# Who scales W, in which order squares and weight pieces come, and how the query halves are made, in a one-core vision tower

## The diff under test

W's eight blocks are scaled by VectorE (even ones) and ScalarE (odd ones) in turn, where VectorE had done two and ScalarE six. Squares are put ahead of weight pieces in ScalarE's order, and two pieces move from GpSimd to VectorE. In SyncE's list the loads of pieces 9 to 11 stand behind tile 3, and the fill of blank rows stands behind pieces 12 to 15. The angles are carried in turns of a circle (the 1/2pi goes into the norm's factor), which needs two operations where four and an absolute value stood. VectorE makes the two halves of the queries once, in `qhl`, and ScalarE copies them to their four places.

```diff
@@ loads
             load_pieces(0, 5)
             load_x(2)
-            load_pieces(5, 12)
+            load_pieces(5, 9)
             load_x(3)
+            load_pieces(9, 12)
             load_x(4)
+            load_pieces(12, 16)
             sp.wait_ge(pool_consts, 1)
...
             sp.dma_start(out[NTOK:NTOK + SPARE, :], blank[0:SPARE, 0:D]).then_inc(blank_out, 16)
-            load_pieces(12, 16)
+            load_pieces(16, 20)
             sp.wait_ge(blank_out, 32)
...
-            load_pieces(16, 44)
+            load_pieces(20, 44)
@@ GpSimd
-    POOL_PIECES = 42
+    POOL_PIECES = 40
+            pool.wait_ge(gw_ready, NW // 2)
             square_adds(0)
@@ ScalarE
-                cosine(gr + 1, in_group(gr, n * Q, n * Q, TOK), in_group(gr, 0, n * Q, TOK))
-                sc.wait_ge(q_ready, gr + 1)
-                high = qab[0:TOK, 1, t0:t1].rearrange("p t h r d -> p (t h) r d")[:, :, 0:2, :]
-                a.copy(high, spread(qx[0:TOK, t0:t1, :, 0:DK].rearrange("p t h d -> p (t h) d").rearrange("p h (o d) -> p h o d", o=1), 2, 2)).then_inc(side_ready, 1)
+                sc.wait_ge(angle_ready, gr + 2)
+                a.activation(in_group(gr, n * Q, n * Q, TOK), in_group(gr, 0, n * Q, TOK), ACT.Sin,
+                             bias=halfpi[0:TOK, 0:1], scale=-FULL_TURN).then_inc(cos_ready, 1)
+                sc.wait_ge(halves_ready, gr + 1)
+                both = qhl[0:TOK, 0:n].rearrange("p t h l d -> p (t h) l d")
+                one, two = (qab[0:TOK, side, t0:t1].rearrange("p t h r d -> p (t h) r d") for side in range(2))
+                a.copy(one.rearrange("p h (o l) d -> p h o (l d)", o=2),
+                       spread(both.rearrange("p h (o l) d -> p h o (l d)", o=1), 2, 2))
+                for l in range(2):
+                    last = a.copy(two[:, :, 2 * l:2 * l + 2, :], spread(both[:, :, l:l + 1, :], 2, 2))
+                last.then_inc(qab_ready, n)
...
-            squares(0, 0, 2)
-            for j in range(VEC_GAINS, NW):
+            for j in range(1, NW, 2):
                 scaled(j)
-                squares(0, j, j + 1)
+                squares(0, j // 2, j // 2 + 1)
             sc.wait_ge(tok_done, 1)
             a.copy(c1_row, ps[ONE_Q:TOKX, emb_at(0):emb_at(0) + D]).then_inc(c1_ready, 1)
-            squares(1, 0, 3)
-            for j in range(3, NG):
+            squares(0, NW // 2, NW)
+            squares(1, 0, 4)
+            for j in range(4, NG):
+                high_parts(j - 4, j - 3)
                 squares(1, j, j + 1)
-                high_parts(j - 3, j - 2)
-            cosine(0, ctheta[0:TOK, :], ps[0:TOK, 4 * BANK:4 * BANK + Q])
-            for j in range(NG):
+            high_parts(4, 5)
...
+            squares(2, 0, 4)
+            for j in range(4, NG):
+                high_parts(1 + j, 2 + j)
                 squares(2, j, j + 1)
-                if j < 7:
-                    high_parts(5 + j, 6 + j)
-            squares(3, 0, 3)
+            squares(3, 0, 2)
+            high_parts(9, 10)
+            squares(3, 2, 3)
             cosine_of(0)
-            high_parts(12, 13)
-            squares(3, 3, 5)
-            high_parts(13, 14)
-            squares(3, 5, 7)
-            high_parts(14, 15)
-            squares(3, 7, NG)
+            squares(3, 3, NG)
+            high_parts(10, 13)
             squares(4, 0, 2)
             table(1, ACT.Exp)
-            high_parts(15, 16)
+            high_parts(13, 14)
             squares(4, 2, 3)
-            high_parts(16, 17)
+            high_parts(14, 15)
             turned(0)
...
@@ VectorE
-            gains(1)
+            gains(2)
...
-            for j in range(NW):
-                if j >= VEC_GAINS:
-                    dve.wait_ge(w_in[j], 16)
+            gains(4)
+            bias_sum(0)
+            gains(6)
+            for j in range(1, NW):
+                dve.wait_ge(w_in[j], 16)
                 bias_sum(j)
...
-                link(normalize(g, lambda t: angles[:, (t - t0) * Q:(t - t0 + 1) * Q], lambda t: h0[0:TOK, t, :]))
-                reduce_angle((turned, angles), turns[0:TOK, 0:n * Q])
+                link(normalize(g, lambda t: angles[:, (t - t0) * Q:(t - t0 + 1) * Q], lambda t: h0[0:TOK, t, :], 0.5 / math.pi))
+
+                whole = turns[0:TOK, 0:n * Q]
+                link(v.tensor_scalar(whole, angles, 0.25, MAGIC, ALU.add, ALU.add))
+                v.scalar_tensor_tensor(angles, whole, MAGIC, angles, ALU.subtract, ALU.subtract).then_inc(angle_ready, 1)
...
+                high, low = (qhl[0:TOK, 0:n, :, l, :].rearrange("p t h d -> p (t h) d") for l in range(2))
+                qs = angles.rearrange("p (h d) -> p h d", d=DK)
...
+                link(v.tensor_copy(high, qs))
+                v.tensor_tensor(low, qs, high, ALU.subtract).then_inc(halves_ready, 1)
                 v.tensor_copy(qx[0:TOK, t0:t1, :, 0:DK], q.rearrange("p t (h d) -> p t h d", d=DK)).then_inc(q_ready, 1)
-
-                qs = spread(angles.rearrange("p (h o d) -> p h o d", o=1, d=DK), 2, 2)
-                one, two = (qab[0:TOK, side, t0:t1].rearrange("p t h r d -> p (t h) r d") for side in range(2))
-                link(v.tensor_copy(one[:, :, 0:4:2, :], qs))
-                v.tensor_tensor(one[:, :, 1:4:2, :], qs, one[:, :, 0:4:2, :], ALU.subtract)
-                dve.wait_ge(side_ready, g + 1)
-                v.tensor_tensor(two[:, :, 2:4, :], qs, two[:, :, 0:2, :], ALU.subtract).then_inc(qab_ready, n)
@@ TensorE
-                        if t == 0 and k // KC < VEC_GAINS:
-                            pe.wait_ge(gw_ready, k // KC + 1)
-                        elif t == 0:
-                            pe.wait_ge(gw_scaled, k // KC + 1 - VEC_GAINS)
+                        if t == 0:
+                            pe.wait_ge(gw_scaled if k // KC % 2 else gw_ready, k // KC // 2 + 1)
```

More of the change, by code:

```diff
@@ L64, in vit_tower @@
     MAGIC = 1.5 * 2.0 ** 23
+    FULL_TURN = 6.283185
     TWO_PI_A = 6.28125
@@ L71, in vit_tower @@
     PB = 4
-    POOL_PIECES = 42
-    VEC_GAINS = 2
+    POOL_PIECES = 40
     X1 = 2
@@ L208, in vit_tower @@
         oT = sb("oT", [Q, 3, TOK])
+        qhl = sb("qhl", [P, 2, HEADS, 2, DK], f16)
         xs = sb("xs", [P, TILES, 2, ROW])
@@ L327, in vit_tower @@
         q_ready = sem("q_ready")
-        side_ready = sem("side_ready")
+        halves_ready = sem("halves_ready")
         qab_ready = sem("qab_ready")
@@ L561, in _ @@
                     g.iota(xs[:, t, k, ROW - 2:ROW - 1].bitcast(i32), pattern=[[0, 1]], base=t * TOK, channel_multiplier=1)
-            rests(14, 34)
+            rests(14, 32)
             low_parts(0)
-            rests(34, 37)
+            rests(32, 35)
             low_parts(1)
-            rests(37, 39)
+            rests(35, 37)
             low_parts(2)
-            rests(39, POOL_PIECES)
+            rests(37, POOL_PIECES)
             pool.wait_ge(hot_ready, 1)
@@ L697, in high_parts @@
                     a.copy(hi_w[:, to:to + PW], stage[:, n % STAGES, :]).then_inc(hi_done, 1)
[L699 to L704, removed]
             def cosine_of(gr):
@@ L772, in _ @@
             table(0, ACT.Square)
-            squares(0, 0, 2)
-            for j in range(VEC_GAINS, NW):
+            for j in range(1, NW, 2):
                 scaled(j)
-                squares(0, j, j + 1)
+                squares(0, j // 2, j // 2 + 1)
             sc.wait_ge(tok_done, 1)
             a.copy(c1_row, ps[ONE_Q:TOKX, emb_at(0):emb_at(0) + D]).then_inc(c1_ready, 1)
-            squares(1, 0, 3)
-            for j in range(3, NG):
+            squares(0, NW // 2, NW)
+            squares(1, 0, 4)
+            for j in range(4, NG):
+                high_parts(j - 4, j - 3)
                 squares(1, j, j + 1)
-                high_parts(j - 3, j - 2)
-            cosine(0, ctheta[0:TOK, :], ps[0:TOK, 4 * BANK:4 * BANK + Q])
-            for j in range(NG):
+            high_parts(4, 5)
+            turn = ps[0:TOK, 4 * BANK:4 * BANK + Q]
+            sc.wait_ge(angle_ready, 1)
+            a.activation(turn, turn, ACT.Abs).then_inc(abs_done, 1)
+            sc.wait_ge(abs_done, 1)
+            a.activation(ctheta[0:TOK, :], turn, ACT.Sin, bias=halfpi[0:TOK, 0:1], scale=-1.0).then_inc(cos_ready, 1)
+            squares(2, 0, 4)
+            for j in range(4, NG):
+                high_parts(1 + j, 2 + j)
                 squares(2, j, j + 1)
-                if j < 7:
-                    high_parts(5 + j, 6 + j)
-            squares(3, 0, 3)
+            squares(3, 0, 2)
+            high_parts(9, 10)
+            squares(3, 2, 3)
             cosine_of(0)
-            high_parts(12, 13)
-            squares(3, 3, 5)
-            high_parts(13, 14)
-            squares(3, 5, 7)
-            high_parts(14, 15)
-            squares(3, 7, NG)
+            squares(3, 3, NG)
+            high_parts(10, 13)
             squares(4, 0, 2)
             table(1, ACT.Exp)
-            high_parts(15, 16)
+            high_parts(13, 14)
```

(81 more changed lines are left out.)

## What the kernel has to compute

```python
patches = ...                                   # (64*9, 4096): 576 tokens, padded to 5 tiles of 117
y = _layernorm(patches, ln1_g, ln1_b)
y = jnp.einsum('bnd,dk->bnk', y, W_proj) + b_proj        # 4096 -> 192
h = _layernorm(y, ln2_g, ln2_b)

xs = layernorm(h)[..., :96]
q = jnp.cos(xs) * jnp.cos(theta)                # 12 heads of 8
scores = q q^T / sqrt(8), inside each image of 9 tokens
h = h + (softmax(scores) @ q) @ W_combine.T

xf = layernorm(h)
logits = xf @ router_w.T                        # 8 experts, the best 2
out = sum over e of (silu(xf @ Wg[e].T) * (xf @ Wu[e].T)) @ Wd[e].T * w_e
return h + out
```

## Baseline

| | before |
|---|---|
| median of 3 runs | 240.34 us (235.64 to 241.19) |
| profiled execution | 238.83 us, span 237.0 us |
| mean granted TensorE clock | 0.873 of full speed |
| TensorE matmul, busy | 201.8 us (85%) |
| VectorE / ScalarE / GpSimd, busy | 141.9 / 136.9 / 133.0 us |
| ScalarE waiting for staged weights, 0 to 130 us | 13.8 us in 2 waits, the longest 10.1 |
| TensorE waiting for VectorE's squares | 6.3 us, one wait |

### Its profile

The page is one execution under the profiler, slowest core; times in us unless marked ns, Lnnn a source line. Parts: engine busy times, 40 slices in busy tenths (PEclk is TensorE's granted clock), DMA queues, the critical chain, the costliest instruction groups (busy, mean ns, idle before and its releaser), DMA issues.

```text
span 237.0 us, 4618 instructions
## 1 busy us (share of the span) xinstructions
PE 201.8 (85%) x1433; PEld 163.9 (69%) x1433; DVE 141.9 (60%) x490; ACT 136.9 (58%) x322; POOL 133.0 (56%) x186
## 2 busy tenths in 40 slices
PE   0888999989089996988875999999999999999960
PEld 0666999889089995977754476677767776667740
DVE  1994378970469648747377487778865545544430
ACT  0797379830786849755564777666654454444430
POOL 7166094995454697647489885766522243322222
PEclk9999999999959887555555599999999999999995
DMA  5999999399930057554458544787341112223221
GB/s 174 340 372 324 276 421 402 159 298 264 256 116 4 0 147 221 142 156 122 134 168 225 157 121 125 169 208 172 59 107 19 17 19 39 42 39 44 23 26 17
DMA packets 20384, 36.29 MB, mean 153 GB/s; under 512 B 3817, under 2 KB 10249, under 8 KB 19977
## 3 DMA queue, kind: packets, MB, share of 16 engines
q1 hardware_dynamic: 17417, 33.24, 46.0%
q0 software_dynamic: 2944, 2.76, 7.9%
HBM read 31.63 MB, written 4.36 MB: 152 GB/s over the span
## 4 chain that ended last, share of the span: by engine, by line
PE 63%; DMA 13%; ACT 7%; SPq 5%; POOL 4%; issue 4%; DVE 2%; POOLq 1%; ACTq 0%; DVEq 0%
DMA stage<-w_exp 8%; PE ps L1271 8%; PE ps L1225 6%; PE ps L1413 5%; PE ps L1418 5%; PE ps L1415 5%; PE ps L1417 5%; PE ps L1414 5%; PE ps L1425 4%; POOL h L534 4%; PE ps L1382 3%; PE ps L1439 3%; PE ps L1441 3%; PE ps L1440 3%; DMA experts<-x_t 3%
## 5 line engine op out<-in xcount | busy, mean ns | idle before, releaser
L1225 PE MATMUL ps<-experts 128*117 128x193 f32 (+1 forms) x320 | 60.7, 347 | 9.5 <-DVE experts L962 6.4
L1225 PEld LDWEIGHTS ps<-experts 128*117 128x117 f32 (+1 forms) x320 | 55.7, 192 | 12.3 <-DMA experts<-x_t 8.3
L413 POOL TENSOR_TENSOR experts<-stage,experts 128x528 bf16<-128x528 f32 x42 | 49.0, 1194 | 19.1 <-ACT experts L697 19.1
L697 ACT CAST experts<-stage 128x528 f16<-128x528 f32 x64 | 39.1, 630 | 13.8 <-DMA stage<-w_exp 13.8
L1166 DVE TENSOR_TENSOR shared<-shared,ps 128x256 f32<-128x256 f32 x48 | 20.2, 420 | 36.4 <-ACT shared L852 36.4
L852 ACT ACTIVATE shared<-ps 128x256 f32<-128x256 f32 x48 | 18.4, 383 | 30.6 <-PE ps L1418 30.4
L643 POOL DMA_INDIRECT out<-shared x8 | 12.4, 1544 | 29.8 <-ACT shared L877 27.1
L534 POOL TENSOR_TENSOR experts<-experts 128x468 f32<-128x468 f32 x14 | 16.4, 1174 | 17.3 <-ACT experts L681 17.2
L1439 PE MATMUL ps<-experts,shared 128*128 128x192 f16 (+1 forms) x96 | 23.6, 246 | 1.6 <-DVE shared L1171 1.6
L643 POOL DMA_INDIRECT out<-shared,slot_row x8 | 13.0, 1625 | 20.3 <-ACT shared L877 20.3
L681 ACT ACTIVATE experts<-experts 128x468 f32<-128x468 f32 x39 | 22.3, 588 | 3.4 <-DMA experts<-x_t 1.6
(11 more groups left out here) (234 smaller groups left out, 386.0 us busy)
## 6 DMA issues: line engine op xcount, KB each, us to landing
stage<-w_exp SPq DMA_DIRECT2D x64, 264.0 KB, 3.1
experts<-x_t SPq DMA_DIRECT2D x3, 1888.0 KB, 9.4
experts<-w_proj SPq DMA_DIRECT2D x8, 384.0 KB, 6.6
experts<-x_t SPq DMA_DIRECT2D x8, 236.0 KB, 6.9
experts<-x_t SPq DMA_DIRECT2D x2, 944.0 KB, 5.7
slot_x<-experts SPq DMA_DIRECT2D x1, 1032.0 KB, 12.3
shared<-slot_x SPq DMA_DIRECT2D x8, 129.0 KB, 2.2
out<-h SPq DMA_DIRECT2D x1, 351.0 KB
```

What stands on the lines that cost most here:

```text
L413: ops.tensor_tensor(lo_w[:, to + EW:to + EW + PW], stage[:, n % STAGES, :], hi_w[:, to:to + PW], ALU.subtract).then_inc(split_pool if on_p ...
L697: a.copy(hi_w[:, to:to + PW], stage[:, n % STAGES, :]).then_inc(hi_done, 1)
L1225: last = mm(dst, xbuf[:, t % 2, k, 0:m], gw[:, k, :], start=k == 0, stop=k == KT - 1)
```

## On the chip

Change in run time: -4.8%.

| | before | changed |
|---|---|---|
| median of 10 runs | 239.68 us (235.64 to 242.82) | 229.71 us (224.83 to 233.13) |
| ratio | | 0.9523, 95% interval 0.9351 to 0.9695 |
| profiled execution | 238.83 us, span 237.0 us | 230.02 us, span 227.8 us |
| granted TensorE clock, whole span | 0.873 | 0.883 |
| first turn of rows for the experts | 128.23 us | 118.71 us |

The kernel takes 10.0 us less. The ratio is taken from runs near the fastest of each kernel and leaves the others out, so it need not equal the ratio of the medians. In the traces the first turn of rows (the transposes of the experts' first rows, where the expert stage begins) comes 9.52 us earlier, and the span is 9.2 us shorter (237.0 - 227.8): the gain lies ahead of that stage, which gives 0.3 us back.

The account below looks back on a forecast made before the run. The bound was taken to be TensorE's wait in mid-embedding for tile 3's late squares. Terms 6.3 + 1 + 1 + 0.7 = 9 us off 240.3 us gave 231.3 us, range 227 to 236.

Parts of the forecast that it names:

- the main term: Embedding stage, behind tile 3: TensorE's 6.34 us idle wait for that tile's squares goes, nearly all on the path; 6.3 us.
- the scaling: Scaling of W, tile 0: six gaps of ScalarE's pacing are about 2 us; tile 2 waits for its load, so 1 us.
- the clock: Last 32 matmuls of tile 4, 7.16 us against 5.51 for tile 1's, may run at the higher clock; 0.7 us.
- the angles: Shorter angle arithmetic saves VectorE under 1 us per tile pair, copies cost ScalarE about as much; beside TensorE's path, 0.
- the wait only moves: Counter-case: ScalarE's weight pieces and query copies arrive late between scores of tiles 0 to 3; kernel takes 238 us.
- Four squares of tile 2 in a row: Before tile 3's square sum: GpSimd's additions start earlier and remove most of the 1.42 us wait; 1 us.

## Afterwards

### Why the prediction was right, and where its terms were not

The forecast was 231.3 us, 227 to 236; the change took the kernel from 239.68 to 229.71 us. The direction, the size and the main term were right. Of the small terms the scaling gave nothing that the traces show, the clock gave more than was put down and elsewhere, and the angles, set to zero, are not zero. That the total of 9 us comes so near the 9.72 us up to the first scores is in part luck, as terms that were off by about 1 us one way and 1.5 us the other cancel in it.

**The main cause is the order in which squares, weight pieces and loads stand.** In the kernel before, TensorE stood idle for 6.34 us behind the embedding of tile 3, until that tile's squares were added, and ScalarE had waited 10.09 us for a weight piece that stood ahead of those squares in its program. With the new orders alone, and scaling, angles and query halves as before, the kernel took 231.42 us beside 239.33 us of the kernel before: 7.9 of the 10 to 11 us that the whole change gave. By the ratios to the kernel before it is less of the whole, 0.9711 (0.9551 to 0.987) against 0.9523 and 0.9497 in two measurements of the whole change, about 3 of 5 per cent. In its trace, and in that of the whole change, the idle time behind tile 3 is gone.

**Neither the load list nor the squares alone give the whole.** With only the load list changed the kernel took 234.34 us; with only the squares moved ahead of the pieces it took 239.34 us, nothing gained. The second moved the squares of tile 3 only, not the rest of ScalarE's order, so how much of the missing 2.9 us is this rest and how much is the two acting together is not shown. In the latter the sum of tile 3 was on time and TensorE then idled 5.91 us for ScalarE's copy of the turned queries, which now stood behind the same late pieces. This is the way in which the forecast might have ended on the other side (the wait only moves); it comes true when the pieces are still late, and not when they land by about 55 us as in the changed kernel. With only the load list changed, the first of the three pieces moved behind tile 3 came late among the squares of tile 2 and cost 1.93 us on ScalarE; with the squares first it did not.

**The clock was counted, at the wrong place and too low.** The forecast had 0.7 us from the last 32 matmuls of tile 4 at the higher clock. They take 7.16 us before and after. The clock showed directly behind the idle time instead: the 8 small sums took 1.73 us before and 0.88 after, the first 8 matmuls of tile 4 took 2.88 and 1.53. The sum of tile 3 begins 7.54 us earlier and the first scores 9.72 us earlier, so 2.18 us come from between them. The granted clock between 60 and 70 us rose from 0.70 to 1.00. The 0.70 is a mean, with TensorE busy only 4.20 us of the 10: the clock read 1.00 up to 64.0 us, while TensorE already stood idle, and 0.50 from 64.5 to 70.5. Matmuls of 128x193 took about 0.36 us after the wait (2.88 / 8) and 0.19 without it (1.53 / 8). The clock fell 4.5 us into the idle time; in the kernel with only the squares moved, TensorE ended its last matmul before the wait at 62.05 us, and the clock read 0.99 up to 67.0 us and 0.50 from there to 67.9. That the idling brings the fall about is an estimate from these two traces. Idling is not all of it: in the changed kernel the clock also fell at 72 us (0.54 from 72.0 to 72.5, 0.50 up to 75), with no wait of TensorE listed since 61.03 us.

**The scaling of W: 1 us was forecast for the start of tile 2, and the traces show none of it.** Tile 2's embedding began at 36.11 us before and at 35.83 after, and with the old scaling put back into the changed kernel at 35.75. The forecast had tile 2 wait for its load, and the load for the squares of tile 0. SyncE issued that load at 25.57 us before and at 25.60 after, each time right behind the loads of five pieces; in the kernel before, those squares had been done since 21.18 us, so they did not hold it. Tile 0 was scaled and embedded 1.2 us earlier (TensorE reached tile 1 at 21.62 us instead of 22.78), but the change makes GpSimd wait for VectorE's scaling. It now starts adding tile 0's squares at 16.56 us instead of 10.14, ends at 28.24 instead of 23.17, and TensorE waits 1.16 us for that sum in the middle of tile 1. With the old scaling put back the time was still 231.78 us, against 229.71 and 228.29 us of the whole change in two measurements, and the difference in the traces up to the expert stage is one stretch of 12 matmuls at 3.90 instead of 2.23 us, at a granted clock of 0.54. Whether that comes from the scaling stays open.

**Four squares of tile 2 in a row: 1 us forecast, 0.76 us measured.** Tile 3's embedding began 1.04 us earlier (47.68 instead of 48.72 us), of which 0.28 are tile 2's. The wait for GpSimd's sum fell from 1.42 to 0.68 us; in a second trace of the changed kernel it was 0.90.

**The angles and query halves: zero forecast, and that step was wrong in the trace.** The forecast had VectorE saving under 1 us for a pair of tiles, beside TensorE's path. In the trace it saves 2.0 us (3.25 instead of 5.25 us from the norm to the next addition), and the path passes there once the big wait is gone: VectorE's additions pace the squares of tile 3, three pieces and ScalarE's copy of the turned queries follow, and TensorE waits for the copy. The cleanest comparison has the new orders and the old scaling in both kernels: the old angles left a wait of 1.33 us for the copy and the new ones 0.20, and the first scores came 0.88 us earlier. The times, 231.42 and 231.78 us, show no gain, as 12 matmuls behind the scores ran 3.90 instead of 2.23 us. With the angles alone put back into the changed kernel the wait was 2.48 us and the time 233.11 us, beside 228.29 us for the whole change. These 4.8 us are more than the angles' own: 32 matmuls ran 7.18 instead of 5.51 us at 28.88 us, before all query angles, and 12 behind the scores 3.74 instead of 2.23. So the direct share is near 1 us by the first pair and not settled beyond that.

**The sum of it.** By the traces, up to the first scores: 1.04 us of earlier start of tile 3 (0.28 and 0.76); 6.50 us from that start to the sum of the tile (10.58 instead of 17.08), of which 6.34 are the idle time; and 2.18 us from the sum to the scores, in which the clock's gain is already less the 0.20 us wait. They make the 9.72 us. The forecast had 9.

**What stays open** is the last 2 to 3 us between the orders alone (231.42 us) and everything (229.71 and 228.29). With the angles added to the orders the kernel took 231.78 us, with the scaling added 233.11 us, so that in these times neither alone gives anything and both together do. In the traces the whole change is 0.79 us ahead of the orders alone where the expert stage begins (118.71 against 119.50 us). The parts do not add, each part was measured in four to six executions, which spread over 3 to 5 us, and the traces differ mainly in where TensorE's clock falls (12 matmuls behind the scores ran at a clock of 0.54 with the old scaling and 0.57 with the old angles, and took 2.23 us with the orders alone and with the whole change).

### What to carry to other kernels

When a program in fixed order hits a wait of 10 us, look at everything that stands behind the waiting instruction, and at what the transfer itself is queued behind; moving one of the two can move the wait one step on and gain nothing, as 239.34 us showed. Before a term is called "beside the path", ask what will be the path once the big wait is gone: here it ran through an engine that had been free before. Look at the matmuls behind a long wait too: here they ran at a granted clock of 0.50 up to 70.5 us, and with the wait gone about 2.2 us more were saved on top of its 6.34.

### What the runs showed of the hardware that was not expected

- The same kernel took 225.74 to 231.15 us in six executions, with a granted clock of 0.908 to 0.877, and 224.83 to 233.13 us in ten others. The spread of the six is half the size of the whole effect, and a comparison of parts that differ by 2 us can't be read from one execution.
- After the same 1.16 to 1.17 us of idle time, 32 matmuls took 7.18 us in one trace (granted clock 0.76) and 5.51 in another (1.00). After a wait of 6.34 us 8 matmuls took 2.88 us against 1.53 in the changed kernel, after one of 5.91 us 12 took 4.16 against 2.18, and after one of 2.70 us 64 took 13.52 against 10.74.
- The clock also fell with TensorE hardly idle: in the changed kernel the last 32 matmuls of tile 4 took 7.16 us at a granted clock of 0.76, against 5.51 us for 32 of tile 1 at 1.00, with no wait of TensorE listed between 61.03 and 79.91 us. They stand right behind two sets of 24 matmuls that write 9 columns each, but so do they in the kernel with only the squares moved, where they took 5.49 us (0.96 from 80 to 88 us), so the cause is not shown.
